# A vision tower on one core: row projections in an order by weight height, paired heads, and fillers split in two

### What is the reference?

```python
q = silu(x @ Wq); k = silu(x @ Wk); v = silu(x @ Wv)        # 12 heads of 16
energy = einsum('bhnd,bhmd->bhnm', q, k) * decay
out = einsum('bhnm,bhmd->bhnd', energy, v)
out = out * sigmoid(x @ Wg1 @ Wg2)
out = layernorm(out @ Wo)
```

### What does the change do?

Four things change together.

1. `project_rows` issues the three 128-row passes of a group first and then the three 64-row passes, tile 0, tile 2, tile 1. With `upper=64` (used where the second chunk holds its features twice: `v1`, `v2`, the second router) tile 2 takes the upper half of the array.
2. The first attention drops the padding: two heads share 32 partitions. `v1` gets 16 zero columns between the two heads of a pair; `decay_values` issues a matmul with zero weights over the slot, then the first heads of the six pairs, then the second heads, which add into the same 32 rows. Six pairs make 192 rows, so gate and output have a 128-row and a 64-row chunk: `gate1` is two matmuls of 32 rows for three of 96, `gated` is two DVE instructions for one, and `project_out1` is `project_rows` (with the lower half only), six matmuls for nine.
3. The order within a group is `qk1`, `g1`, `v1`, `gate1` on PE and `qk1`, `g1`, `v1`, `gate1` on ACT. `v1` takes two ACT instructions for one, `gate1` one for two. A group takes seven slots of the ring for eight.
4. `keep_warm(10)` stands at the end of the first 19 blocks, ahead of the wait and the branch, and `keep_warm(56)` after it in place of `keep_warm(78)`.

```diff
-            def project_rows(lhs, w, g, key, ready, *freed_by):
+            def project_rows(lhs, w, g, key, ready, *freed_by, upper=0):
                 slot = take(pe, key, *freed_by)
-                for i, t in enumerate(group_tiles(g)):
-                    dst = by_tile(slot, w.shape[2])[:, i, :]
-                    for c, rows in enumerate((128, E - 128)):
-                        last = mm(dst, lhs[0:rows, c, tile_cols(t)], w[0:rows, c, :], start=(c == 0), stop=(c == 1))
+                dst, first = by_tile(slot, w.shape[2]), g * GROUP
+                for i in range(GROUP):
+                    mm(dst[:, i, :], lhs[:, 0, tile_cols(first + i)], w[:, 0, :], start=(i != 1), stop=False,
+                       skip_group_check=True)
+                for i in (0, 2, 1):
+                    half = slice(upper, upper + 64) if i == 2 else slice(0, 64)
+                    last = mm(dst[:, i, :], lhs[half, 1, tile_cols(first + i)], w[half, 1, :], start=False, stop=True,
+                              skip_group_check=True)
                 last.then_inc(S[ready], 1)
...
-                project_rows(x_t, wv1_sb, g, ("v1", g), "v1_done", ("v1_silu", g + 1))
                 slot = take(pe, ("g1", g), ("g1_copied", g + 1))
...
+                project_rows(x_t, wv1_sb, g, ("v1", g), "v1_done", ("v1_silu", g + 1), upper=64)
                 pe.wait_ge(S["g1_copied"], g + 1)
-                for u, parts in enumerate(((0, 1), (2,))):
-                    slot = take(pe, ("gate1", g, u), ("gate1_tanh", 2 * g + u + 1))
-                    for b, m in enumerate(parts):
-                        last = mm(slot[:, b, 0:COLS], wg2_sb[:, m, :], g1_t[:, gcols(g)], start=True, stop=True)
-                    last.then_inc(S["gate1_done"], 1)
+                slot = take(pe, ("gate1", g), ("gate1_tanh", g + 1))
+                for c in range(2):
+                    copy = slice(32 * c, 32 * c + 32)
+                    last = mm(slot[:, c, 0:COLS], wg2_sb[copy, :], g1_t[copy, gcols(g)], start=True, stop=True)
+                last.then_inc(S["gate1_done"], 1)
...
-                for m in range(3):
-                    for j in range(4):
-                        at = t * E + (4 * m + j) * HD1
-                        last = mm(slot[32 * j:32 * j + 32, 0, m * ROWS:(m + 1) * ROWS], v1_wide[:, at:at + 32],
-                                  p_buf[:, t % PB, j * 3 + m, :], start=True, stop=True)
+                mm(slot[:, 0, 0:2 * ROWS], zeros_bf[:], ident_bf[0:ROWS, 0:1].to_broadcast([ROWS, 2 * ROWS]), start=True, stop=False,
+                   skip_group_check=True)
+                for s in range(2):
+                    for q in range(HEADS // 2):
+                        c, r = q // 4, 32 * (q % 4)
+                        m, j = (s, q) if c == 0 else (2, 2 * (q - 4) + s)
+                        at = t * V1 + q * 3 * HD1 + s * HD1
+                        last = mm(slot[r:r + 32, 0, c * ROWS:(c + 1) * ROWS], v1_wide[:, at:at + 32],
+                                  p_buf[:, t % PB, j * 3 + m, :], start=False, stop=(s == 1), skip_group_check=True)
...
-                slot = take(pe, ("attn1", g), ("attn1_normed", g + 1))
-                for i, t in enumerate(group_tiles(g)):
-                    for m in range(3):
-                        last = mm(by_tile(slot)[:, i, :], o1_c[:, m, tile_cols(t)], wo1_sb[:, m, :],
-                                  start=(m == 0), stop=(m == 2))
-                last.then_inc(S["attn1_done"], 1)
+                project_rows(o1_c, wo1_sb, g, ("attn1", g), "attn1_done", ("attn1_normed", g + 1))
...
+                if when == "first":
+                    keep_warm(10)
                 pe.wait_ge(S[f"{when}_out"], len(blocks))
...
-            keep_warm(78)
+            keep_warm(56)
...
+            nc.gpsimd.memset(v1_wide.rearrange("p (q x) -> p q x", x=3 * HD1)[:, :, HD1:2 * HD1], 0.0)
+            nc.gpsimd.memset(zeros_bf[:], 0.0).then_inc(S["v1_edge"], 1)
...
+                act.wait_ge(S["g1_done"], g + 1)
+                fn(g1_t[:, gcols(g)], slot_of[("g1", g)][0:64, 0, 0:COLS], ACT.Copy).then_inc(S["g1_copied"], 1)
                 act.wait_ge(S["v1_done"], g + 1)
+                values = by_tile(slot_of[("v1", g)]).rearrange("p t (q s d) -> p t q s d", s=2, d=HD1)
+                for s in range(2):
+                    last = fn(v1[:, gt(g), :, 2 * s * HD1:(2 * s + 1) * HD1], values[:, :, :, s, :], ACT.Silu)
+                last.then_inc(S["v1_silu"], 1)
+                act.wait_ge(S["gate1_done"], g + 1)
+                fn(gate1[:, :, gcols(g)], slot_of[("gate1", g)][:, :, 0:COLS], ACT.Tanh, scale=0.5).then_inc(S["gate1_tanh"], 1)
...
-                v.scalar_tensor_tensor(o1_c[:, :, tile_cols(t)], gate1[:, :, tile_cols(t)], 1.0,
-                                       slot_of[("decay_out", t)][:, 0, 0:COLS].rearrange("p (m n) -> p m n", m=3),
-                                       ALU.add, ALU.mult).then_inc(S["o1_gated"], 1)
+                for c, rows in enumerate((128, E - 128)):
+                    last = v.scalar_tensor_tensor(o1_c[0:rows, c, tile_cols(t)], gate1[0:rows, c, tile_cols(t)], 1.0,
+                                                  slot_of[("decay_out", t)][0:rows, 0, c * ROWS:(c + 1) * ROWS],
+                                                  ALU.add, ALU.mult)
+                last.then_inc(S["o1_gated"], 1)
```

More of the change, by code:

```diff
@@ L177, in vit_tower @@
         wv1_sb = part(area_w, 1152, 128, "c n", c=2, n=E)
-        wo1_sb = part(area_w, 1152 + 2 * E, 128, "m n", m=3, n=E)
-        wg1_sb = part(area_w, 1152 + 5 * E, 128, "c n", c=2, n=KH)
-        wg2_sb = part(area_w, 1152 + 5 * E + 2 * KH, KH, "m n", m=3, n=128)
+        wo1_sb = part(area_w, 1152 + 2 * E, 128, "c n", c=2, n=E)
+        wg1_sb = part(area_w, 1152 + 5 * E, 128, "c n", c=2, n=64)
+        wg2_sb = part(area_w, 1152 + 5 * E + 2 * KH, 64, "n", n=128)
         decay = part(area_w, 1152 + 5 * E + 2 * KH + 384, ROWS, "j m n", j=4, m=3, n=ROWS)
@@ L198, in vit_tower @@
         qk1 = part(area_c, 0, 128, "a m n", a=2, m=3, n=TILES * ROWS)
[L199 to L203, removed]
+        V1 = HEADS // 2 * 3 * HD1
+        v1 = part(area_d, 0, ROWS, "t q x", t=TILES, q=HEADS // 2, x=3 * HD1)
+        v1_wide = area_d[0:ROWS, 0:TILES * V1]
+        g1_t = part(area_d, TILES * V1, 64, "n", n=TILES * ROWS)
+        gate1, o1_c = (part(area_a, n * 3 * TILES * ROWS, 128, "c n", c=2, n=TILES * ROWS) for n in range(2))
         o_rows = sb("o_rows", [ROWS, TILES, E])
@@ L243, in vit_tower @@
         ones_bf = sb("ones_bf", [128, 128], BF16)
+        zeros_bf = sb("zeros_bf", [ROWS, 128], BF16)
         hot = sb("hot", [ROWS, 2, TILES, EXPERTS0])
@@ L429, in _ @@
                 packed_pairs(pairs, x_t[:, :, gcols(g)], 2 * (g + 1)).then_inc(S["qk1_done"], 3)
-                project_rows(x_t, wv1_sb, g, ("v1", g), "v1_done", ("v1_silu", g + 1))
                 slot = take(pe, ("g1", g), ("g1_copied", g + 1))
                 for c, rows in enumerate((128, 64)):
-                    last = mm(slot[0:KH, 0, 0:COLS], wg1_sb[0:rows, c, :], x_t[0:rows, c, gcols(g)], start=(c == 0),
+                    last = mm(slot[0:64, 0, 0:COLS], wg1_sb[0:rows, c, :], x_t[0:rows, c, gcols(g)], start=(c == 0),
                               stop=(c == 1))
                 last.then_inc(S["g1_done"], 1)
+                project_rows(x_t, wv1_sb, g, ("v1", g), "v1_done", ("v1_silu", g + 1), upper=64)
                 pe.wait_ge(S["g1_copied"], g + 1)
-                for u, parts in enumerate(((0, 1), (2,))):
-                    slot = take(pe, ("gate1", g, u), ("gate1_tanh", 2 * g + u + 1))
-                    for b, m in enumerate(parts):
-                        last = mm(slot[:, b, 0:COLS], wg2_sb[:, m, :], g1_t[:, gcols(g)], start=True, stop=True)
-                    last.then_inc(S["gate1_done"], 1)
+                slot = take(pe, ("gate1", g), ("gate1_tanh", g + 1))
[3 more added lines that the diff above has]
+                last.then_inc(S["gate1_done"], 1)
             def energies(t):
@@ L524, in _ @@
                         swap_qk2(g, u - 1)
-                project_rows(x_t, wv2_sb, g, ("v2", g), "v2_done", ("v2_copied", g + 1))
+                project_rows(x_t, wv2_sb, g, ("v2", g), "v2_done", ("v2_copied", g + 1), upper=64)
                 swap_qk2(g, 3)
@@ L844, in router_logits1 @@
                 pe.wait_ge(S["x_t_ready"], 2 * (4 + g + 1))
-                project_rows(x_t, wr1_sb, g, ("logits1", g), "logits1_done", ("logits1_sigmoid", g + 1))
+                project_rows(x_t, wr1_sb, g, ("logits1", g), "logits1_done", ("logits1_sigmoid", g + 1), upper=64)
             def scored(g):
@@ L1442, in gated @@
                 dve.wait_ge(S["decay_out_done"], t + 1)
-                dve.wait_ge(S["gate1_tanh"], 2 * (t // GROUP) + 2)
-                v.scalar_tensor_tensor(o1_c[:, :, tile_cols(t)], gate1[:, :, tile_cols(t)], 1.0,
```

(18 more changed lines are left out.)

1 line of the change is left out of this document (removed).

### What did one profiled run look like?

The page is one execution under the profiler, slowest core; times in us unless marked ns, Lnnn a source line. Parts: engine busy times, 40 slices in busy tenths (PEclk is TensorE's granted clock), DMA queues, the critical chain, the costliest instruction groups (busy, mean ns, idle before and its releaser), DMA issues.

```text
span 409.2 us, 7048 instructions
## 1 busy us (share of the span) xinstructions
PE 364.5 (89%) x2673; PEld 257.6 (63%) x2673; DVE 229.2 (56%) x658; ACT 136.2 (33%) x375; POOL 93.7 (23%) x104
## 2 busy tenths in 40 slices
PE   0579997999999999899799899969988889999996
PEld 0578555665556668764698799934546756566653
DVE  3936607669555552376154422218397698985763
ACT  1134431012326895220422233200318656221310
POOL 0411300026442443001355655310000001000000
PEclk9999999999999999999999999979999699999999
DMA  8980000018000000139288972138000000000000
GB/s 218 342 220 2 0 0 3 2 26 322 0 3 0 2 1 2 34 100 365 70 299 270 281 254 67 34 85 306 4 0 2 2 2 2 0 0 2 26 2 19
DMA packets 16471, 34.46 MB, mean 84 GB/s; under 512 B 3358, under 2 KB 8910, under 8 KB 16308
## 3 DMA queue, kind: packets, MB, share of 16 engines
q1 hardware_dynamic: 14554, 29.60, 22.5%
q0 software_dynamic: 1824, 4.36, 3.4%
q10 hardware_dynamic: 58, 0.03, 0.0%
HBM read 30.97 MB, written 3.13 MB: 83 GB/s over the span
## 4 chain that ended last, share of the span: by engine, by line
PE 69%; DVE 16%; issue 4%; DMA 4%; ACT 4%; POOL 1%; SPq 1%; DVEq 0%; POOLq 0%; ACTq 0%
PE slot L384 8%; PE slot L476 6%; PE slot L727 6%; PE slot L390 5%; PE slot L675 5%; PE slot L741 4%; PE slot L368 4%; PE slot L733 4%; PE slot L414 3%; PE slot L539 3%; PE slot L611 3%; PE slot L512 3%; DMA area_c<-xs_dram,area_d 2%; PE slot L576 2%; PE slot L602 2%
## 5 line engine op out<-in xcount | busy, mean ns | idle before, releaser
L476 PE MATMUL slot<-ident_bf 128*128 128x512 bf16 x236 | 56.9, 393 | 4.4 <-issue 3.9
L1004 POOL TENSOR_TENSOR rstd<-var_eps,half_neg 111x3 f32<-111x3 f32 x20 | 17.3, 867 | 183.7 <-DVE var_eps L1386 103.0
L476 PEld LDWEIGHTS slot<-ident_bf 128*128 128x128 bf16 x236 | 22.6, 101 | 31.4 <-issue 8.0
L1709 DVE TENSOR_TENSOR area_c<-area_c,slot 128x384 f32<-128x384 f32 x19 | 10.5, 555 | 49.7 <-ACT area_c L1249 39.6
L1090 POOL DMA_INDIRECT ys_dram<-area_c,area_d x19 | 21.7, 1142 | 31.5 <-DVE area_c L1718 31.5
L1527 DVE TENSOR_REDUCE nmax<-slot 111x6 f32<-111x666 f32 (+2 forms) x24 | 20.4, 848 | 12.7 <-PE slot L539 8.2
L1182 ACT ACTIVATE area_e<-slot,nmax 111x111 f32<-111x111 f32 x72 | 24.2, 376 | 6.2 <-DVE nmax L1527 6.2
L1075 POOL DMA_INDIRECT area_c<-xs_dram,area_d x19 | 18.6, 979 | 19.9 <-DVE area_d L1643 14.4
L675 PE MATMUL slot<-area_b,area_w 128*111 128x192 f32 (+1 forms) x108 | 22.9, 341 | 0.1
L1237 ACT ACTIVATE area_c<-slot,norm_cols_sb 128x128 f32<-128x128 f32 x38 | 11.9, 365 | 31.2 <-PE slot L716 31.2
L384 PE MATMUL slot<-x_t,area_a 128*128 128x333 f32 (+1 forms) x72 | 21.8, 426 | 0.0
(11 more groups left out here) (258 smaller groups left out, 755.0 us busy)
## 6 DMA issues: line engine op xcount, KB each, us to landing
area_e<-w_gate_up SPq DMA_DIRECT2D x10, 576.0 KB, 5.1
area_a<-w_gate_up SPq DMA_DIRECT2D x9, 576.0 KB, 4.2
area_w<-w_down SPq DMA_DIRECT2D x13, 288.0 KB, 6.0
area_a<-patches SPq DMA_DIRECT2D x6, 336.0 KB, 5.4
area_e<-w_down SPq DMA_DIRECT2D x6, 288.0 KB, 7.4
area_a<-w SPq DMA_DIRECT2D x1, 1728.0 KB, 9.5
area_c<-ys_dram SPq DMA_DIRECT2D x4, 252.0 KB, 4.3
w_tern_sb<-w_tern SPq DMA_DIRECT2D x1, 864.0 KB, 11.9
```

Of the source, the lines that this page charges most:

```text
L476: mm(bank, ident_bf[:], ident_bf[:].unsqueeze(1).to_broadcast([128, 4, 128]), start=True, stop=True)
L1004: nc.gpsimd.tensor_tensor(rstd[:, norm, gt(g)], ve[:, norm, gt(g)], half_neg[:, gt(g)], ALU.pow).then_inc(S["norm_rstd"], 1)
```

### What were the times without the change?

| what | us |
|---|---|
| median of three runs (lowest, highest) | 409.55 (407.78, 410.82) |
| the profiled execution | 411.08 |
| its span, first to last instruction | 409.2 |
| PE busy in the span | 364.5 (89%) |
| PE weight loads busy | 257.6 (63%) |
| DVE busy | 229.2 (56%) |
| ACT busy | 136.2 (33%) |
| POOL busy | 93.7 (23%) |
| mean granted TensorE clock | 0.981 of full |

### What did the forecast say?

PE was taken to carry 69% of the chain of waits, with DVE pacing the tile loop. Savings of 4.35 + 0.35 + 2.0 + 0.6 + 5.3 = 12.6 from 411.08 gave 398.5, less 1 carried over 397.5 us; range 394.5 to 403.

### Did it help?

New time over old: 0.971, so faster.

The changed kernel takes 397.99 us (median; 396.59 to 399.03) beside 410.19 for the kernel before on the same chip (407.78 to 414.26): 0.971 of its time, 95% interval 0.966 to 0.976. It is faster, and the forecast of 397.5 missed by 0.5 us.

A forecast was written before the change was run, and what follows sets the result against it.

The forecast's parts named there:

- first attention, projections: First attention up to the first energies: these move from 63.05 to 58.7, saving 4.35 us (3.3 to 4.8).
- loop over tiles: First attention's tiles: PE takes over the pace at 2.25 us, output projections get shorter; saves 0.35 (1.0 to a 0.5 loss).
- v2: Second attention's row projection, two on the chain: saves 2.0 us in all.
- routers: Routers' six passes, about 0.2 us saved on each of three on the chain: 0.6 (0 to 1.5).
- fillers: Tokens' return: 56 fillers at full clock end earlier than the 78, 5.9 us saved, 5.3 taken.
- the 1 us carried over: Part of the profiled execution's 1.5 us above the median, subtracted from 398.5 to reach 397.5.
- the good ends: Best cases of the terms, 0.45, 0.65, 0.5, 0.6 and 0.6 us, taking the range down to 394.5.
- Row projections: `v1` and `v2`, passes of one height together: inside 2.0 us each, 1.0 saved for each.
- the rival that the order saves nothing: Row projections: weight loads show within one height too; 5.1 us less saved, 402.6 us; chance 0.08.
- The wait that was named as late next: First attention, group 1: DVE's rows are ready only at 47.68, so `qk1` starts at 48.8 for 50.63.
- The rival in which the small matmuls go one after another: `decay_values`, six times: 24 instructions in a row take 6.3 us for 0.79, making 427.5; chance 0.03.
- The rival in which the ten delay it: Branch ahead of the 56 fillers: the wait at its head holds the queue until the ten are done; chance 0.12.

The follow-up runs named there:

- control: The changed kernel itself run once more, beside three edits of it: 398.54 us, 0.969 of the kernel before.
- alternating: The changed kernel with the old order in every row projection (128-row then 64-row pass for each tile, lower half): 403.15 us, 0.983 of the kernel before.
- gap_fillers: The changed kernel with four fillers ahead of the second group's turned x and 25 for 16 ahead of the first expert blocks: 396.31 us, 0.963 of the kernel before.
- best: The changed kernel with four fillers ahead of the second group's turned x, 25 for 16 ahead of the first blocks, and no zeroing matmul: 395.49 us, ratio 0.963.
- no_zeroing: The changed kernel without the zeroing matmul in decay_values, the first heads of pairs 0 to 3 starting the sum: 399.32 us, 0.970 of the kernel before.
- fillers_only: The kernel before with only the fillers at the tokens' return changed (10 ahead of the branch, 56 after, for 78): 405.45 us, ratio 0.987.
- no_ten_again: The changed kernel without the ten fillers ahead of the branch, second run, in more rounds: 398.85 us, 0.976 of the kernel before.

### Why was the prediction right?

Term by term, from the stretches above:

| term (us saved) | forecast | after | control |
|---|---|---|---|
| first attention, projections | 4.35 | 2.87 | 4.58 |
| loop over tiles | 0.35 | 0.78 | 0.78 |
| `v2` | 2.0 | 2.00 | 2.00 |
| routers | 0.6 | 0.73 | 0.73 |
| fillers | 5.3 | 6.29 | 6.59 |
| start, blocks, rest | 0 | -0.59 | -2.14 |
| sum | 12.6 | 12.08 | 12.54 |

The sum is nearer than its terms: the misses of -1.5, +0.4, +0.1, +1.0 and -0.6 us in the profile of after cancel to -0.5, which is luck. Nor does the result tell whether the 1 us carried over for the profiled execution was right: 397.99 lies midway between 397.5 and 398.5. Two slips of the working change nothing: the 0.24 ahead of each load is idle time of the load side, not of PE's matmul side, and the good ends listed for the range add up to 2.8 us, 394.7 for the 394.5 stated.

**Row projections.** Right in mechanism and size: 2.0 forecast, 1.99 and 1.89 measured. `alternating` shows the mechanism, and the rival that the order saves nothing falls with it: 5.6 us by stretches, where that rival's price was 5.1. Within one height no load shows: the six load instructions of 128 rows run beside the passes in 0.92 us without a gap.

**First attention.** The wait that was named as late next is there: PE stands 0.88 us for DVE's `xn`. Without what follows it the term would be 4.58 (control) for 4.35. What the term left out is what followed this wait; a half-clock stretch stands only in the prediction's last sentence, among what would make it wrong. Granted clock 0.50 from 47.75 to 51.15 stretches `qk1` from 3.63 to 5.32, 1.7 us. Of the fourteen profiles here, six have PE idle for 0.87 to 0.89 ahead of this turning, and in five of them `qk1` runs at half clock; in the eight others PE is idle there for 0.55 or not at all, and `qk1` runs at full clock in all eight. The clock fell 1.1 to 1.7 us after PE had work again, not in the wait. So the faster projections made the gap after which the clock mostly fell. `gap_fillers` and `best`, where four fillers fill the gap and `qk1` takes 3.63, fit this; that the gap is the cause is not shown beyond these counts, and what makes the sixth an exception stays open. The `silu` of `v1`, for which 0.9 and 0.1 of signal were taken, is shorter: in the second group ACT begins at 58.26, 0.04 behind the last pass (57.58 + 0.64), its two instructions of 288 columns take 0.71 together for one of 576 at 0.65, and the first energies follow at 59.02, 0.05 later.

**Loop.** TensorE took over the pace, as forecast, with 2.15 for 2.25 a tile. The zeroing costs 0.20 of it (`no_zeroing`: 1.95), the estimate of 0.2. The two changes of shape that the zeroing brings show less than the 0.24 between heights: the load side stands for 0.10 ahead of the zeroing's load (65.91 to 66.01) and 0.11 behind it (66.11 to 66.22):

```profile
64.95 0.96 PEld L454 LDWEIGHTS slot<-area_c 32*111 32x111 f32 x24 [0.17 <-issue]
66.01 0.10 PEld L462 LDWEIGHTS slot<-ident_bf,zeros_bf 111*128 111x128 bf16 x1
66.22 0.71 PEld L469 LDWEIGHTS slot<-area_e,area_d 111*32 111x32 f32 x24
```

`gated` came at 0.43, below its lower bound of 0.49. The rival in which the small matmuls go one after another is refuted by 0.95 for all twelve (24 instructions), not 6.3.

**Routers.** 0.73 for the first mixture's pair; what the second's adds lies in the last stretch, whose length varies too much to show it (110.6 to 113.2 in the fourteen profiles).

**Fillers.** The sequencer did run ahead: the branch begins at 263.7, when DVE's copy of the last block's output ends (263.30 + 0.36), while the ten run until 265.4. The rival in which the ten delay it falls; no run has such a delay, so none shows its price. Nor does a profile of the changed kernel show the 5.3 of the sum: 6.29 us were saved here and 6.59 in the control, with all 56 at a granted clock of 1.00 behind 1.68 and 2.01 us idle, which is the full-clock value of 5.9 and a little more. Nearest to 5.3 is the 5.2 of `fillers_only`: the idle stretch was 2.21, the granted clock 0.50 from 276.9 to 280.3, the 56 took 13.95, and they held the answer by 1.1 us.

**What the sum left out.** The 19 blocks took 70.7 to 74.5 in the fourteen profiles, the start of `qk1` lay between 35.2 and 38.7, and neither goes with an edit of that stretch; the profile of before had the blocks near their shortest. The 2.25 that the blocks lost is no part of the change that I could show. It goes with the clock: the eight profiles with a half-clock stretch of 3.4 us in the blocks or just ahead of them (six of them between 190 and 195 us, as in after) take 72.7 to 74.5 for the blocks, the six without one, that of before among them, 70.7 to 71.9. What brings such a stretch stays open.

### What carries over to other kernels?

Order passes by the height of their weights before you count columns: each change of height showed 0.24 us without a load here, and the order with the halves was worth 5.6 of some 12 us. Trim fillers to what the engine waited for takes, and not below: 56 for 78, with ten ahead of the branch, gave 5 to 6.6 us, 40 for 56 nothing but a longer idle stretch with half clock behind it. When a stage becomes faster only up to another engine's result, look at the new wait and at the clock behind it: here `qk1` took 1.7 us more in five of six profiles with a wait of 0.88, and not in the two in which four fillers filled it.

### What did the hardware show that was not expected?

A wait of 0.88 us, which costs little in itself, was followed by 3.4 us at half clock, in five executions out of six with the same wait. The longer gap ahead of the 56 or 40 fillers, 1.68 to 2.06 us with ten fillers before it, was not, in eight profiles; in `fillers_only`, where it was 2.21, it was, as it was in `no_ten_again` at 4.37. So the length of a gap alone did not tell here whether the clock would fall. Whether the ten fillers or the shorter gap that they leave keep it is not separated. Clearing 222 columns of a slot by a matmul with zero weights cost 0.20 us on the way.
